# Attention's softmax sums inverted in compact form and spread over the rows through DRAM

## The diff under test

The sums of a pair's two heads are gathered from one row each into a compact tile `den` (128 partitions x 8), inverted there, written to DRAM (`rden`) and read back with a broadcast into `rd`, 32 rows for each head. The scaling waits for that read. In the loop of the sync queue the store of a result moves one pair later; GpSimd scales the group 0 of pair m-2 early in pair m, and group 1 of pair m-1 at its end. The last pair's trip through DRAM, and the last stores, lie in `mix`.

```diff
--- before.py
+++ after.py
@@ -242,7 +242,8 @@
 
 
 
-    def __init__(self, m, v_all):
+    def __init__(self, m, v_all, rden):
+        self.rden = rden
         self.stage = m.sb("a_stage", [P, 2, S])
         self.second = v_all[:, 0].rearrange("p k h d -> p (k h d)").rearrange("p (c t) -> p c t", t=S)
         self.a_hi = m.sb("a_hi", [P, DC, S], F32R)
@@ -254,9 +255,12 @@
         self.r_lo = m.sb("rw_lo", [P, DC, P], F32R)
         self.o = [[m.sb(f"o{p}{g}", [P, 512]) for g in range(2)] for p in range(2)]
         self.rd = [m.sb(f"rd{g}", [96, 512]) for g in range(2)]
+        self.den = [m.sb(f"den{g}", [P, 8]) for g in range(2)]
         self.o_done = m.sem("o_done")
         self.den_in = [m.sem(f"den_in{g}") for g in range(2)]
         self.inverted = m.sem("inverted")
+        self.rden_out = [m.sem(f"rden_out{g}") for g in range(2)]
+        self.rd_in = [m.sem(f"rd_in{g}") for g in range(2)]
         self.scaled = m.sem("scaled_o")
         self.o_out = [[m.sem(f"o_out{p}{g}") for g in range(2)] for p in range(2)]
 
@@ -275,13 +279,36 @@
         for x in range(2):
             sp.dma_start(self.rows_of(m, x, g), self.o[m % 2][g][2 * x * HD:(2 * x + 1) * HD, :]).then_inc(self.o_out[m % 2][g], 16)
 
+    def gather(self, sp, m, g):
+
+        sp.wait_ge(self.o_done, self.place(m, g))
+        if m > 0:
+            sp.wait_ge(self.rden_out[g], 16 * m)
+        for x in range(2):
+            at = (2 * x + 1) * HD
+            sp.dma_start(self.den[g][x * (P // 2):(x + 1) * (P // 2), :],
+                         self.o[m % 2][g][at:at + 1, :].rearrange("o (p k) -> o p k", k=8)).then_inc(self.den_in[g], 16)
+
     def invert(self, dve, m, g):
         dve.wait_ge(self.den_in[g], 32 * (m + 1))
-        dve.reciprocal(self.rd[g][:], self.rd[g][:]).then_inc(self.inverted, 1)
+        dve.reciprocal(self.den[g][:], self.den[g][:]).then_inc(self.inverted, 1)
+
+    def give(self, sp, m, g):
+        sp.wait_ge(self.inverted, self.place(m, g))
+        sp.dma_start(self.rden[m, g].rearrange("x (p k) -> (x p) k", k=8), self.den[g][:]).then_inc(self.rden_out[g], 16)
+
+    def spread(self, sp, m, g):
+
+        sp.wait_ge(self.rden_out[g], 16 * (m + 1))
+        if m > 0:
+            sp.wait_ge(self.scaled, self.place(m - 1, g))
+        for x in range(2):
+            sp.dma_start(self.rd[g][2 * x * HD:(2 * x + 1) * HD, :],
+                         self.rden[m, g, x:x + 1, :].to_broadcast([HD, 512])).then_inc(self.rd_in[g], 16)
 
     def scale(self, pool, m, g):
         o = self.o[m % 2][g][0:3 * HD, :]
-        pool.wait_ge(self.inverted, self.place(m, g))
+        pool.wait_ge(self.rd_in[g], 32 * (m + 1))
         pool.tensor_tensor(o, o, self.rd[g][:], ALU.mult).then_inc(self.scaled, 1)
 
 
@@ -352,15 +379,6 @@
                 sp.dma_start(f32(qs[i % RING][3 * HD:3 * HD + 1, :].rearrange("o (t x) -> o t x", x=P)),
                              f32(neg_row[i % 4][:, :])).then_inc(row_in[i % 4], 16)
 
-            def shift(m, g):
-
-                sp.wait_ge(o_done, kept.place(m, g))
-                if m > 0:
-                    sp.wait_ge(kept.scaled, kept.place(m - 1, g))
-                for x in range(2):
-                    sp.dma_start(kept.rd[g][2 * x * HD:(2 * x + 1) * HD, :],
-                                 o_sb[m % 2][g][(2 * x + 1) * HD:(2 * x + 2) * HD, :]).then_inc(kept.den_in[g], 16)
-
             def store(m, g):
 
                 if m == 0:
@@ -390,22 +408,27 @@
                 if m + 1 < NP2:
                     send_row(2 * m + 2)
                 if m > 0:
-                    shift(m - 1, 1)
+                    kept.gather(sp, m - 1, 1)
                 zero(2 * m, 0)
+                if m > 1:
+                    store(m - 2, 1)
                 if m > 0:
-                    shift(m - 1, 0)
+                    kept.give(sp, m - 1, 1)
+                    kept.gather(sp, m - 1, 0)
+                    kept.spread(sp, m - 1, 1)
                 if m + 1 < NP2:
                     send_row(2 * m + 3)
-                if m > 0:
-                    store(m - 1, 1)
                 if 0 < m and 2 * m + RING - 2 < NH:
                     for x in range(2):
                         load(2 * m + RING - 2 + x)
+                if m > 1:
+                    store(m - 2, 0)
                 if m > 0:
-                    store(m - 1, 0)
+                    kept.give(sp, m - 1, 0)
+                    kept.spread(sp, m - 1, 0)
                 zero(2 * m + 1, 1)
             for g in (1, 0):
-                shift(NP2 - 1, g)
+                kept.gather(sp, NP2 - 1, g)
             for p in range(2):
                 sp.wait_ge(zeroed[p], 16 * NP2)
 
@@ -465,17 +488,17 @@
                 masks(m, 2)
                 if 1 <= m and m + 1 < NP2:
                     values(m + 1)
-                if m in (3, 5, 7, 9):
-                    split((m - 3) // 2, 1)
+                if m > 1:
+                    kept.scale(pool, m - 2, 0)
                 masks(m, 3)
+                if m in (4, 6, 8, 10):
+                    split((m - 4) // 2, 1)
+                masks(m, 4)
+                if m in (4, 6, 8, 10):
+                    split((m - 4) // 2, 0)
+                masks(m, 5)
                 if m > 0:
                     kept.scale(pool, m - 1, 1)
-                masks(m, 4)
-                if m in (3, 5, 7, 9):
-                    split((m - 3) // 2, 0)
-                masks(m, 5)
-                if m > 0:
-                    kept.scale(pool, m - 1, 0)
                 if m == 0:
                     weights()
             pool.wait_ge(w_low, 2)
@@ -677,11 +700,17 @@
                 sp.dma_start(x1_all[:, g * TG:(g + 1) * TG, :],
                              x[g * G:(g + 1) * G, :].rearrange("(t p) d -> p t d", p=P)).then_inc(x_in[g], 16)
             for g in (1, 0):
-                kept.store(sp, LAST, g)
+                kept.give(sp, LAST, g)
+            for g in (1, 0):
+                kept.spread(sp, LAST, g)
+            for m in (LAST - 1, LAST):
+                for g in (1, 0):
+                    kept.store(sp, m, g)
 
         @block.gpsimd
         def _(pool):
             pool.memset(eps[:], EPS).then_inc(eps_made, 1)
+            kept.scale(pool, LAST - 1, 0)
             for g in (1, 0):
                 kept.scale(pool, LAST, g)
             for s in range(2):
@@ -1497,6 +1526,7 @@
 
     dram = lambda name, shape: nc.dram_tensor(name, shape, F32, kind="Internal").ap()
     q_hi, q_lo, k_hi, k_lo = (dram(n, (B * D, S)) for n in ("q_hi", "q_lo", "k_hi", "k_lo"))
+    rden = dram("rden", (NH // 2, 2, 2, S // 2))
     xs, ys = dram("xs", ((TILES_MAX + 2) * P, D)), dram("ys", ((TILES_MAX + 2) * P, D))
     with ExitStack() as ctx:
         m = Mem(nc, ctx)
@@ -1505,7 +1535,7 @@
             right = Mem(nc, early, "right")
             v_all = right.sb("v_all", [P, B, KB, H, HD])
             project(nc, xT, w_qkv, q_hi, q_lo, k_hi, k_lo, v_all)
-            kept = Kept(right, v_all)
+            kept = Kept(right, v_all, rden)
             attend(nc, q_hi, q_lo, k_hi, k_lo, v_all, kept, ident, w_out, router_wT, xs[T:, :])
             x1_all = m.sb("x1_all", [P, NT, D])
             logits = m.sb("logits", [P, NT, E])
```

## The computation

```python
qkv = (x @ w_qkv).reshape(b, s, 3, HEADS, HEAD_DIM)
q, k, v = qkv[:, :, 0] / sqrt(HEAD_DIM), qkv[:, :, 1], qkv[:, :, 2]
scores = jnp.einsum('bqhd,bkhd->bhqk', q, k)
scores = jnp.where(causal_mask[None, None], scores, NEG)
attn = jax.nn.softmax(scores, axis=-1)
out = jnp.einsum('bhqk,bkhd->bqhd', attn, v).reshape(b, s, HIDDEN)
x = layernorm(x + out @ w_out)
x = layernorm(x + moe(x))
```

## Where the time went without the edit

| | before |
|---|---|
| median of 3 runs | 1368.6 us (1367.09 to 1370.02) |
| profiled execution: time, span | 1368.68 us, 1367.0 us |
| PE busy | 1069.3 us (78%) |
| DVE busy | 731.3 us (53%) |
| POOL busy | 535.2 us (39%) |
| ACT busy | 504.8 us (37%) |
| L280 DVE RECIPROCAL, 96x512 | x32, 106.8 us, mean 3339 ns |
| L285 POOL scaling, 96x512 | x32, median 1264 ns |
| L361 DMA rd<-o, issue to landing | x64, median 2.0 us |

### One profiled run, no edit

How to read it: one execution, slowest core, us unless ns; L and a number is a source line. 1 busy time by engine, 2 the same in 40 slices (tenths; PEclk the granted TensorE clock), 3 DMA queues, 4 the chain that set the end, 5 groups by cost and what they waited for, 6 DMA issues and landing times. The chain is left out here.

```text
span 1367.0 us, 19616 instructions
## 1 busy us (share of the span) xinstructions
PE 1069.3 (78%) x5066; PEld 766.8 (56%) x5067; DVE 731.3 (53%) x1261; ACT 504.8 (37%) x934; POOL 535.2 (39%) x453
## 2 busy tenths in 40 slices
PE   6999599888878888787951695999999999999000
PEld 5777455444444444445740484787778778887000
DVE  3333566665766667655759442334344434443676
ACT  2222024343433344352231142455555565544121
POOL 4000104231322312222403678356756666431774
PEclk9999759887998899999985798999999999999555
DMA  8333643444545454426024797757767667532786
GB/s 307 124 123 123 156 115 98 117 125 125 136 113 149 118 141 135 113 84 209 1 92 186 267 323 290 257 198 274 249 210 275 215 227 262 207 132 92 232 291 222
DMA packets 96036, 243.09 MB, mean 178 GB/s; under 512 B 14064, under 2 KB 14320, under 8 KB 91760
## 3 DMA queue, kind: packets, MB, share of 16 engines
q1 hardware_dynamic: 80128, 157.02, 36.4%
q0 software_dynamic: 15856, 85.47, 17.7%
HBM read 136.40 MB, written 97.52 MB: 171 GB/s over the span
## 5 line engine op out<-in xcount | busy, mean ns | idle before, releaser
L543 DVE TENSOR_REDUCE mx<-ps_s 128x1 f32<-128x512 f32 (+3 forms) x384 | 197.4, 548 | 148.1 <-PE ps_s L566 106.2
L1133 POOL TENSOR_TENSOR expert_w_lo<-w_raw,expert_w_hi 128x3072 fp32r<-128x3072 f32 x31 | 211.3, 6815 | 159.0 <-ACT expert_w_hi L1209 158.9
L500 ACT ACTIVATE probs<-ps_st 128x512 f32<-128x512 f32 (+1 forms) x320 | 160.6, 554 | 267.2 <-PE ps_st L586 266.2
L441 POOL TENSOR_SCALAR_AFFINE_SELECT probs<-probs 128x256 f32<-128x256 f32 x128 | 51.0, 407 | 322.3 <-ACT probs L500 321.1
L607 PE MATMUL ps_o<-probs,vs 128*64 128x512 f32 (+3 forms) x768 | 166.4, 561 | 0.0
L566 PE MATMUL ps_s<-ks,qs 96*128 96x512 f32 (+3 forms) x384 | 151.6, 421 | 15.8 <-DVE mx L535 15.1
L1286 DVE TENSOR_SCALAR gu<-ps_gu 128x512 f32<-128x512 f32 x96 | 66.3, 691 | 176.0 <-PE ps_gu L105 176.0
L105 PE MATMUL ps_gu<-expert_w_hi,xT_hi 128*128 (+1 forms) x384 | 152.6, 398 | 7.0 <-POOL expert_w_lo L1133 2.8
L586 PE MATMUL ps_st<-qs,ks 97*128 97x512 f32 (+3 forms) x384 | 150.6, 428 | 1.3 <-ACT probs L500 1.3
L105 PE MATMUL ps_gu<-expert_w_hi,xT_lo 128*128 (+1 forms) x384 | 151.2, 394 | 0.0
L105 PE MATMUL ps_gu<-expert_w_lo,xT_hi 128*128 (+1 forms) x384 | 150.6, 392 | 0.0
(11 more groups left out here) (189 smaller groups left out, 1930.4 us busy)
## 6 DMA issues: line engine op xcount, KB each, us to landing
w_raw<-in_weights_dram POOLq DMA_DIRECT2D x30, 1536.0 KB, 6.9
xs<-zeros SPq DMA_DIRECT2D x32, 784.0 KB
xt<-xs SPq DMA_DIRECT2D x98, 256.0 KB, 2.8
ys<-y SPq DMA_DIRECT2D x96, 256.0 KB
qs<-q_hi SPq DMA_DIRECT2D x64, 128.0 KB, 3.2
ks<-k_hi SPq DMA_DIRECT2D x64, 128.0 KB, 3.4
w_raw<-in_weights_dram SPq DMA_DIRECT2D x3, 1536.0 KB, 16.6
ys<-zeros_e POOLq DMA_DIRECT2D x9, 512.0 KB, 7.4
```

What stands on the lines that cost most here:

```text
L441: pool.affine_select(out=at, in_=at, compare_op=ALU.is_ge, fill=0.0, base=0, pattern=[[0, 2], [1, P]], channel_multiplier=-1).then_inc(mas ...
L500: act.activation(probs[x][k % 3][:, lo:lo + n], ps_st[u % 3][:, 0:n], ACT.Exp).then_inc(exp_done, 1)
L543: dve.tensor_reduce(out, ps_s[n % 3][:, 0:w], AX.X, ALU.max).then_inc(s_taken, 1)
L1133: pool.tensor_tensor(w_lo[:, slot[q]], w_raw[q % RAW][:], f32(w_hi[:, slot[q]]), ALU.subtract).then_inc(w_low, 1)
```

## Forecast, written ahead of the run

TensorE was taken to bound attention, waiting for VectorE's inversion: 27 x 4.2 = 114 us saved, less about 15 to 20 us, with the end's 5 us added and 6.6 us saved, giving 1273 us, range 1250 to 1312 us.

## On the chip

Change in run time: -7.0%.

| | before | after |
|---|---|---|
| median | 1367.84 us (4 runs) | 1272.84 us (4 runs, 1268.9 to 1275.35) |
| ratio | | 0.9302, interval 0.9274 to 0.9329 |
| span of the profiled execution | 1367.0 us | 1271.2 us |
| DVE busy | 731.3 us | 642.8 us |
| POOL busy | 535.2 us | 534.8 us |

The kernel became 7.0% faster. The page of the profile after, parts 1 and 2: busy time, then tenths in 40 slices.

The account below looks back on a forecast made before the run.

Parts of the forecast that it names:

- The bound: TensorE, held up by the reciprocal at the turn of the maxima: Attention: one 96 x 512 reciprocal holds VectorE 3.34 us ahead of a head's last three maxima; TensorE's turn waits for them.
- The price is the wait and the clock together: Attention's heads: 27 turns waited 66.6 us and the wait also costs clock, so the price is read from whole heads.
- The 0.83 that the prediction read: Granted clock in the profiled stretch of attention with inversions, against 1.00 in the stretch without them.
- A head without the inversion takes 10.2 us: Attention: two turns without inversion stood 10.2 us apart, against 14.5 us a head with it; 27 x 4.2 = 114 us.
- The missing outputs and scaling: The 24 us stretch lacks outputs and scaling and has less traffic; one reason for taking off about 15 to 20 us.
- Part of the waits will stay: Attention's heads: some waits remain, some with a drop of the clock; within the 15 to 20 us taken off.
- the step on the trip through DRAM: Two transfers of about 2 us added to each result, but scaling and store come later and the next row has chunks to spare.
- The reciprocal of 8 columns takes 0.1 us: VectorE's inversion in attention: 8 elements to a partition, estimated at 0.1 us from 3.34 us for 512.
- The end of attention is even: End of attention: the trip adds some 5 us, the last two reciprocals save 6.6 us, both beside TensorE's first-batch work.
- The way to slower: GpSimd standing at the scaling: Attention: GpSimd waits at the scaling for the spread, masks come late, TensorE waits at the mask: 1385 us; slower 0.04.
- the two added transfers: The trip through DRAM adds two transfers of about 2 us to each attention result.
- one lump of 15 to 20 us: Taken off the 114 us for attention: the 24 us stretch lacks outputs, scaling and some traffic, and part of the waits stays.

## Review

### Why the prediction was right, and which steps missed

The forecast was 1273 us, the measured median 1272.84 us. The main cause of the gain is that VectorE's inversion of 96x512 sums, 3.34 us ahead of the last maxima of a head, became one of 128x8 at 0.19 us, so that TensorE no longer waits for these maxima at each head, nor loses clock after most of these waits. In the 26 heads from the sixth turn of maxima to the last, a head's time fell from 14.46 to 11.05 us, 88.7 of the 95.8 us by which the span became shorter.

- **The bound: TensorE, held up by the reciprocal at the turn of the maxima** (the matmul that turns a head's finished maxima into a row). Right. With only the reciprocal of the kernel before cut to 8 of its 512 columns, and its order and copies unchanged, the head's time fell from 14.46 to 10.51 us. With a spare reciprocal of 96x512 put beside the small ones in the changed kernel, it was 14.97 us, and the two runs of the whole kernel took 1379.4 and 1396.3 us. The later stores and the new order carried none of the gain in the heads; they, or the smaller copies, carry the 3.2 us at the end of attention.
- **The price is the wait and the clock together.** Right, and it is what made the forecast large enough: the waits alone were 66.6 us. In the 26 heads the change took 53.0 us of waits away (64.1 - 11.1) and 35.7 us of time at the lower clock (the rest of 88.7 us), while the mean granted clock went from 0.87 to 0.98. The 0.83 that the prediction read is of one stretch of 50 us.
- **A head without the inversion takes 10.2 us.** This step missed by a little. The figure was read between two turns of the kernel before, and heads alternate: with the reciprocal cut to 8 columns the turns stood alternately 9.8 and 11.0 us apart, with 3.3 and 5.2 us of transposed scores between them. The turn read was one of the short kind with a wait of 0.36 us in it; the next, less its wait of 2.54 us, was 11.1 us already in the kernel before. With almost no wait left (2.0 us over 26 heads), a head took 10.51 us in the mean. Over 27 heads that is 8 us. The missing outputs and scaling that the prediction took off for were not the reason: with both in, the short kind took 9.8 us.
- **Part of the waits will stay.** They did: 11.1 us of waits and 4.8 us at the lower clock over the 26 heads. But the step on the trip through DRAM failed: it said that the two more transfers of each result are hidden, since the scaling and the store come later and the next head's row has chunks to spare. The sync queue works in order and stands at the spread (the read back from DRAM into the rows) until the reciprocals have landed there (32.2 us in 16 waits); the next gather of sums then comes late, in one place 3.6 us after its data was ready, and VectorE stood 11.3 us in 8 waits, up to 2.6 us in one, for gathered sums ahead of the turn. This cost (11.05 - 10.51) x 26 = 14 us. With that spread issued behind the next gather instead of ahead of it, a head took 10.51 instead of 11.05 us and the kernel 1259.4 us; with the inversion moved behind the last maximum, which leaves the late gather as it is, only 1267.2 us.
- **The reciprocal of 8 columns takes 0.1 us.** It took 0.19 us; the durations are about 0.14 us plus 6.25 ns for each column (0.189, 1.739 and 3.339 us for 8, 256 and 512). Over 27 heads the miss is 2.4 us at most. The Trainium skill (VectorE: DVE Perf Modes, "First, the fixed hardware budget") says that the reciprocal runs as an iterative divide with a repeat count of 8. In the trace of before it took 4.8 times as long as a maximum over as many columns: 3.34 us against 0.69 us for 128x512.
- **The end of attention is even.** It was forecast at some 5 us more for the trip and 6.6 us less for two long reciprocals, beside TensorE's work. From the last turn to the next stage it became 3.2 us shorter, and that was not the reciprocal's doing: with it cut to 8 columns in the order of before, this stretch took 30.5 us as before, and with the spare reciprocal in the changed order 27.6 us, against 27.3 us in the changed kernel. TensorE's part was the same in both; before, the sync queue issued its last copies of sums until 633.0 us, 5.2 us after the last output was ready, behind a store that had waited for a scaling. Whether the moved store or the smaller copies count is open. The stage itself was as long as before, 74.3 and 74.0 us.
- **The way to slower: GpSimd standing at the scaling.** It did not come: GpSimd waited for the spread only once, 15.2 us in the stage behind attention, which did not become longer. The sum had put the two added transfers at about 2 us each: the write to DRAM took a median of 2.5 us from issue to landing and the read back 2.0 us. The Trainium skill (DMA: Bandwidth & Descriptors, "Anatomy of one DMA — SWDGE (gpsimd) path") fits a fixed cost of about 2.0 us to a transfer issued by GpSimd, with a part for its bytes on top. These were issued by the sync queue, and the gather, the write and the read back had medians of 1.9, 2.5 and 2.0 us.

The forecast fell within 0.2 us of the median because one lump of 15 to 20 us, taken off for other reasons, stood against two misses of 22 us together: 8 us for the head's own work, and 14 us for a wait on the sync queue that it had held to be harmless. The end of attention gave back 3.2 us, some 1.6 us more than the sum had. That closeness is luck. That the time would fall by some 7% is not: the wait and its clock were the cause, as priced.

### What to carry to other kernels

Where a slow instruction is bound by elements in a partition and its data is the same in many rows, invert or compute it once in compact form and spread it; price the gain by the time between two recurring marks with and without it, not by the engine's summed waits, since TensorE's clock may fall after a wait. An engine that is busy half of the time can still bound the kernel if its long instruction stands just ahead of a result that is waited for. In a queue that works in order, issue a step that waits for a landing behind the next step whose data is ready.

### What the runs showed of the hardware

- TensorE's clock fell from 1.00 to 0.50 (2.4 to 1.2 GHz) after some waits between dense work, and stayed there for some 3 to 10 us. In the kernel before it fell after 19 of 26 waits of 2.4 to 2.6 us and not after the other 7. With the reciprocal over 256 columns it fell after four of four waits of 1.50 us, one of nine of 0.94 us and none of 13 of 0.78 us. In the changed kernel it fell after waits of 1.52 and 2.11 us and not after one of 1.32 us. Over the 26 heads, waits of 64.1 us drew 40.5 us of lower clock behind them, waits of 24.6 us drew 9.9 us, and waits of 11.1 us drew 4.8 us. The fall is no fixed price for each wait.
- With only 2.0 us of TensorE's waits left in them, the granted clock stayed at 1.00 for the 273 us of the 26 heads.
- A single copy of a row's 512 sums to 64 partitions of 8 had a median of 1.9 us from issue to landing, the copy of 32 rows of 2 KB each one of 2.0 us, and the write of 128 partitions of 8 to DRAM one of 2.5 us.
